# Score banks dealt by turns with work, six of them in the last 24 units, and a projection moved behind the last unit

## The diff under test

The turns are listed in order and only those with work get a bank, where before every own turn had one set aside. From the ninth unit of the last batch row's seventh half on, the turns go through six banks (4, 5, 6 and 1, 2, 3) instead of three. In the last half the values of the half before are weighed at `k` = 0 and 1 instead of 1 and 3, and its heads are copied at `k` = 2 instead of 3. The output projection of `FIRST` moves from `k` = 12 of the last half to behind its last unit, ahead of the last two weighings.

```diff
-def exp_turn(h, e):
-    passed = sum(e >= 2 * (k + 1) for k in OWN_AT) if h < HALVES - 1 else 0
-    return h * (EXPS + OWN_TURNS) + e + passed
...
-def occupant(turn, first, last):
-    p = turn - 3
-    while p >= 0 and p not in EXP_TURNS:
-        h, n = OWN_TURN_AT[p]
-        if own_work(h, n, first, last):
-            return p
-        p -= 3
-    return p if p >= 0 or not first else None
+def own_work(b, h, n):
+    first, last = b == 0, b == B - 1
     return (not last, not last, not first, not last, not last, not first and n == 0, not first, False)[h]
+def turns_in_order():
+    for b in range(B):
+        for h in range(HALVES):
+            for k in range(PAIRS):
+                yield b, h, "exp", 2 * k
+                yield b, h, "exp", 2 * k + 1
+                if k in OWN_AT and own_work(b, h, OWN_AT.index(k)):
+                    yield b, h, "own", OWN_AT.index(k)
+OUT_FROM = TURN_AT[B - 1, HALVES - 2, "exp", 2 * (2 * PAIRS - LEAD)]
+OUT_BANKS = 6
+def turn_bank(n):
+    j = n - OUT_FROM
+    if j < 0 or j % OUT_BANKS < 3:
+        return 4 + (n if j < 0 else OUT_FROM + j % OUT_BANKS) % 3
+    return j % OUT_BANKS - 2
+def earlier_turn(n):
+    if n < OUT_FROM + 3:
+        return n - 3
+    return n - OUT_BANKS if n >= OUT_FROM + OUT_BANKS else None
...
+                if earlier is None:
+                    pe.wait_ge(max_taken, TOTAL_HALVES * PAIRS - (turn_bank(TURN_AT[turn]) < 2))
+                    return
...
-                        if k == 1 or k == 3:
+                        left = (0, 1) if last and h == HALVES - 1 else (1, 3)
+                        if k in left:
                             if h > 0:
-                                weigh_values(b, h - 1, KT - 2 + k // 2)
+                                weigh_values(b, h - 1, KT - 2 + left.index(k))
...
-                        if last and h == HALVES - 1 and k == 12:
-                            pe.wait_ge(max_taken, TOTAL_HALVES * PAIRS)
-                            project_out(FIRST, psum[:, 0, :], LAST_TILES[FIRST])
...
             batch_row(B - 1, False, True)
+            pe.wait_ge(max_taken, TOTAL_HALVES * PAIRS)
+            project_out(FIRST, psum[:, 0, :], LAST_TILES[FIRST])
             for kt in (KT - 2, KT - 1):
                 weigh_values(B - 1, HALVES - 1, kt)
+            pe.wait_ge(probs_ready, TOTAL_HALVES * EXPS)
             turn_quantised(FIRST, psum[:, 1, :], LAST_TILES[FIRST])
             linear(FIRST, psum[:, 2, :], LAST_TILES[FIRST])
-            pe.wait_ge(probs_ready, TOTAL_HALVES * EXPS)
...
-                        if k == 3 and h > 0:
+                        if k == (2 if last and h == HALVES - 1 else 3) and h > 0:
                             copy_heads(b, h - 1)
```

More of the change, by code:

```diff
@@ L111 @@
 OWN_TURNS = len(OWN_AT)
-def exp_turn(h, e):
-    passed = sum(e >= 2 * (k + 1) for k in OWN_AT) if h < HALVES - 1 else 0
-    return h * (EXPS + OWN_TURNS) + e + passed
[L120 to L131, removed]
-    return (not last, not last, not first, not last, not last, not first and n == 0, not first, False)[h]
-def occupant(turn, first, last):
-    p = turn - 3
-    while p >= 0 and p not in EXP_TURNS:
-        h, n = OWN_TURN_AT[p]
-        if own_work(h, n, first, last):
-            return p
-        p -= 3
-    return p if p >= 0 or not first else None
+def own_work(b, h, n):
+    first, last = b == 0, b == B - 1
+    return (not last, not last, not first, not last, not last, not first and n == 0, not first, False)[h]
+def turns_in_order():
[6 more added lines that the diff above has]
+                    yield b, h, "own", OWN_AT.index(k)
+TURNS = list(turns_in_order())
+TURN_AT = {turn: n for n, turn in enumerate(TURNS)}
+OUT_FROM = TURN_AT[B - 1, HALVES - 2, "exp", 2 * (2 * PAIRS - LEAD)]
[9 more added lines that the diff above has]
+    return n - OUT_BANKS if n >= OUT_FROM + OUT_BANKS else None
 def ahead(h, k):
@@ L254, in lead_excess, with ring @@
             return probs[:, m % PAIRS, 0, :]
-        def ring(turn):
-            return psum[:, 4 + turn % 3, :]
+        def ring(b, h, kind, n):
+            return psum[:, turn_bank(TURN_AT[b, h, kind, n]), :]
         qk_loaded, vo_loaded = sem("qk_loaded"), sem("vo_loaded")
@@ L542, in max_half @@
                     mm.then_inc(max_ready, 1)
-            def wait_bank(b, turn, first, last):
-                nb, tb = b + 1, b - 1
[L547 to L570, removed]
@@ L572, in exp_half, with wait_bank @@
-            def exp_half(h, k, n):
+            def wait_bank(turn):
+                if TURN_AT[turn] < 3:
+                    pe.wait_ge(max_taken, LEAD)
+                    return
+                earlier = earlier_turn(TURN_AT[turn])
+                if earlier is None:
+                    pe.wait_ge(max_taken, TOTAL_HALVES * PAIRS - (turn_bank(TURN_AT[turn]) < 2))
+                    return
+                b, h, kind, n = TURNS[earlier]
+                nb, tb = b + 1, b - 1
+                if kind == "exp":
+                    pe.wait_ge(probs_ready, b * ROW_EXPS + h * EXPS + n + 1)
+                elif h == 0:
+                    pe.wait_ge(xT_copied, 2 * nb + n + 1)
+                elif h == 1:
+                    pe.wait_ge(q_copied, 2 * (nb - 1) + n + 1)
+                elif h == 2:
+                    pe.wait_ge(o_copied, 2 * tb + n + 1)
+                elif h == 3:
+                    pe.wait_ge(k_copied, 2 * (nb - 1) + n + 1)
+                elif h == 4:
+                    pe.wait_ge(v_copied, 2 * nb + n + 1)
+                elif h == 5:
+                    pe.wait_ge(xqT_copied, tb + 1)
+                elif h == 6:
+                    pe.wait_ge(f_copied, 2 * tb + n + 1)
@@ L574, in exp_half @@
+            def exp_half(b, h, k, n):
                 slot, qh, kt, head = h // 2, h % 2, 2 * (k // HPS) + n, k % HPS
                 rows = slice(head % 2 * TILE, head % 2 * TILE + EXP_K)
-                nc.tensor.matmul(ring(exp_turn(h, 2 * k + n)), k_stack[rows, slot, head // 2, kt * 128:(kt + 1) * 128],
+                nc.tensor.matmul(ring(b, h, "exp", 2 * k + n), k_stack[rows, slot, head // 2, kt * 128:(kt + 1) * 128],
                                  q_stack[rows, slot, head // 2, qh * HALF:(qh + 1) * HALF], start=True, stop=True)\
@@ L777, in batch_row @@
                                 max_half(mb, mh, mk, n)
-                            wait_bank(b, exp_turn(h, 2 * k + n), first, last)
-                            exp_half(h, k, n)
-                        if k == 1 or k == 3:
+                            wait_bank((b, h, "exp", 2 * k + n))
+                            exp_half(b, h, k, n)
+                        left = (0, 1) if last and h == HALVES - 1 else (1, 3)
+                        if k in left:
                             if h > 0:
-                                weigh_values(b, h - 1, KT - 2 + k // 2)
+                                weigh_values(b, h - 1, KT - 2 + left.index(k))
                             elif not first:
-                                weigh_values(tb, HALVES - 1, KT - 2 + k // 2)
+                                weigh_values(tb, HALVES - 1, KT - 2 + left.index(k))
                         if k >= 5 and k % 2 == 1:
                             weigh_values(b, h, (k - 5) // 2)
-                        if last and h == HALVES - 1 and k == 12:
-                            pe.wait_ge(max_taken, TOTAL_HALVES * PAIRS)
-                            project_out(FIRST, psum[:, 0, :], LAST_TILES[FIRST])
                         if k in OWN_AT:
                             n = OWN_AT.index(k)
[L793 to L796, removed]
+                            if own_work(b, h, n):
+                                dst, half = ring(b, h, "own", n), (n * KT // 2, (n + 1) * KT // 2)
+                                wait_bank((b, h, "own", n))
                                 if h == 0:
@@ L944, in batch_row @@
                                 act.wait_ge(pv_done, (H - 1) * KT + 2 * (k // HPS) + 2)
-                            nc.scalar.activation(probs[:, k, n, :], ring(exp_turn(h, 2 * k + n)), ACT.Exp)\
+                            nc.scalar.activation(probs[:, k, n, :], ring(b, h, "exp", 2 * k + n), ACT.Exp)\
                                 .then_inc(probs_ready, 1)
-                        if k == 3 and h > 0:
+                        if k == (2 if last and h == HALVES - 1 else 3) and h > 0:
                             copy_heads(b, h - 1)
@@ L953, in batch_row @@
                             n = OWN_AT.index(k)
-                            if own_work(h, n, first, last):
-                                src = ring(own_turn(h, n))
+                            if own_work(b, h, n):
+                                src = ring(b, h, "own", n)
                                 if h == 0:
```

## What the kernel has to compute

```python
# x: 4 batch rows, 1024 tokens, 128 features; 16 heads of 8
def proj(W, b):
    return (jnp.einsum('bld,ed->ble', x, W) + b).reshape(B, L, H, hd)
scores = jnp.einsum('bqhd,bkhd->bhqk', q, k) / scale + alibi[None, :, None, :]
attn = jax.nn.softmax(scores, axis=-1)
out = jnp.einsum('bhqk,bkhd->bqhd', attn, v).reshape(B, L, D)
x = _layernorm(x + jnp.einsum('bld,ed->ble', out, Wo) + bo)
x_q = mxfp4_pseudo_quant(x, delta_act)          # blocks of 32, rounded to 4-bit values
w_q = mxfp4_pseudo_quant(weight, delta_w.reshape(-1, 1))
x = _layernorm(x + jnp.einsum('bsd,od->bso', x_q, w_q) + bias)
```

## Baseline

| | |
|---|---|
| time, median of 3 runs | 755.75 us |
| profiled execution: its time, its span | 755.82 us, 754.0 us |
| busy: PE, DVE, ACT, POOL | 686.3 (91%), 658.6 (87%), 600.1 (80%), 194.1 us (26%) |
| granted TensorE clock, mean of the span | 0.947 |
| granted clock, 687 to 700.5 us, 701 to 712 us, 712 to 719.6 us | 1.00, 0.99, 0.50 |
| chain that ended last: PE, DVE, issue, ACT, DMA | 51%, 40%, 3%, 3%, 2% |

### Profiler output for the unedited kernel

One profiled execution on the slowest core, in us unless ns is written; L12 is line 12 of the kernel. 1 busy time (PEld: TensorE's weight loads), 2 busy tenths in 40 slices (PEclk: granted clock), 3 DMA queues, 4 the chain that ended last, 5 costly groups with the idle time before them and its releaser, 6 DMA issues.

```text
span 754.0 us, 12441 instructions
## 1 busy us (share of the span) xinstructions
PE 686.3 (91%) x4501; PEld 170.7 (23%) x4501; DVE 658.6 (87%) x824; ACT 600.1 (80%) x1144; POOL 194.1 (26%) x350
## 2 busy tenths in 40 slices
PE   8989999999999999999899999999899988998751
PEld 4322212222222221222122221222111221122220
DVE  5388999999999999999999999999999999994367
ACT  4477888888888888888888888888888888889710
POOL 2400210320001416350241416441330013511413
PEclk9559999999999999999999999999999999999855
DMA  2740003342051103342062002342061000000401
GB/s 68 190 102 2 16 16 99 99 99 58 16 113 53 41 2 100 100 99 57 16 161 58 17 17 85 99 99 58 16 144 47 16 15 12 7 16 16 119 21 28
DMA packets 39513, 45.13 MB, mean 60 GB/s; under 512 B 7951, under 2 KB 22422, under 8 KB 39453
## 3 DMA queue, kind: packets, MB, share of 16 engines
q1 hardware_dynamic: 38444, 44.02, 22.1%
q10 hardware_dynamic: 1008, 0.33, 0.2%
HBM read 21.60 MB, written 22.74 MB: 59 GB/s over the span
## 4 chain that ended last, share of the span: by engine, by line
PE 51%; DVE 40%; issue 3%; ACT 3%; DMA 2%; POOL 0%; POOLq 0%; SPq 0%; DVEq 0%
DVE neg_max L992 34%; PE psum L592 19%; PE psum L539 17%; PE psum L576 5%; ACT probs L945 2%; PE psum L609 1%; DVE stats L1038 1%; PE psum L628 1%; DMA denom<-head_outputs 1%; DVE denom L1011 1%; PE psum L648 1%; PE psum L720 1%; PE psum L688 1%; PE psum L721 1%; PE psum L656 1%
## 5 line engine op out<-in xcount | busy, mean ns | idle before, releaser
L992 DVE TENSOR_REDUCE neg_max<-psum 128x1 f32<-128x1024 f32 x488 | 577.6, 1216 | 40.0 <-PE psum L539 35.6
L945 ACT ACTIVATE probs<-psum 128x512 f32<-128x512 f32 x1024 | 536.3, 602 | 91.7 <-PE psum L576 91.4
L576 PE MATMUL psum<-q_stack,k_stack 53*128 53x512 bf16 x1024 | 333.3, 387 | 9.9 <-ACT probs L945 5.8
L539 PE MATMUL psum<-k_stack,q_stack 51*128 51x512 bf16 x976 | 289.8, 384 | 29.3 <-DVE neg_max L992 15.9
L592 PE MATMUL psum<-probs,v_stage 128*32 128x512 f32 x2048 | 275.7, 612 | 0.0
L539 PEld LDWEIGHTS psum<-k_stack,q_stack 51*128 51x128 bf16 x976 | 58.5, 94 | 334.2 <-DVE neg_max L992 250.4
L1319 POOL TENSOR_TENSOR shift_parts<-neg_max,zeros 128x16 bf16<-128x16 f32 x32 | 7.0, 220 | 395.7 <-DVE neg_max L992 379.0
L576 PEld LDWEIGHTS psum<-q_stack,k_stack 53*128 53x128 bf16 x1024 | 72.6, 93 | 104.0 <-ACT probs L945 95.6
L592 PEld LDWEIGHTS psum<-probs,v_stage 128*32 128x32 f32 x2048 | 40.8, 108 | 70.8 <-issue 60.4
L1346 POOL TENSOR_TENSOR v_stage<-v_full,bias_all 128x32 f32<-128x32 f32 x128 | 27.1, 251 | 5.8 <-DVE k_parts L1202 5.8
L885 ACT ACTIVATE heads_sb<-psum 128x512 f32<-128x512 f32 x32 | 19.1, 597 | 6.0 <-PE psum L592 5.3
(11 more groups left out here) (133 smaller groups left out, 344.0 us busy)
## 6 DMA issues: line engine op xcount, KB each, us to landing
head_outputs<-heads_sb SPq DMA_DIRECT2D x32, 256.0 KB, 2.0
q_stack<-query_rows SPq DMA_DIRECT2D x30, 192.0 KB, 4.9
k_stack<-key_rows_scratch SPq DMA_DIRECT2D x30, 192.0 KB, 5.9
query_rows<-q_parts SPq DMA_DIRECT2D x18, 256.0 KB
key_rows_scratch<-k_parts SPq DMA_DIRECT2D x18, 256.0 KB
x_res<-in_x SPq DMA_DIRECT2D x4, 512.0 KB, 6.9
x_in<-in_x SPq DMA_DIRECT2D x3, 512.0 KB, 4.6
numer<-head_outputs SPq DMA_DIRECT2D x3, 512.0 KB, 4.7
```

What stands on the lines that cost most here:

```text
L539: mm = nc.tensor.matmul(max_slot(k)[:, kh, :], q_stack[rows, slot, head // 2, q0:q0 + 128], k_stack[rows, slot, head // 2, kh * 512:(kh + ...
L576: nc.tensor.matmul(ring(exp_turn(h, 2 * k + n)), k_stack[rows, slot, head // 2, kt * 128:(kt + 1) * 128], q_stack[rows, slot, head // 2, q ...
L945: nc.scalar.activation(probs[:, k, n, :], ring(exp_turn(h, 2 * k + n)), ACT.Exp)\
L992: nc.vector.tensor_reduce(neg_max[:, h % 2, column:column + 1], max_slot(k), op=ALU.max, axis=AX.XY, negate=True).then_inc(max_taken, 1)
```

## Forecast, written ahead of the run

VectorE's row maxima and ScalarE's exponentials were taken to bound most of the program at nearly one pace, and VectorE's chain the end. 755.75 - 5.8 (tail) - 3.5 (dealing) = about 746.5 us, range 742.5 to 750.5 us.

## Timing with the edit

The edit saved 1.6% of the run time.

The kernel after takes 743.55 us, the median of four runs (741.87 to 744.72 us); the ratio to the kernel before is 0.9844, with a 95% interval of 0.9818 to 0.9869. A fourth run of the kernel before, at 1409.88 us, is left out of its median.

What follows compares the result with a forecast made beforehand.

Steps and rivals of the forecast that it cites:

- The dealing: Main loop, own turns without work: 17 longer waits go, partly hidden by VectorE's own work, about 0.2 us each, 3.5 us.
- The tail: VectorE's first-token chain: the 3.43 us idle goes and the chain starts about 2.4 us earlier, 5.8 us.
- the last head copy comes far earlier and is not the gain: Last half: the copy moves from 723.2 us to about 714 us, but VectorE must still finish the first tokens' chain.
- the projection would start behind the last scores: End of the last half, TensorE: the first tokens' projection runs at about 710.4 us, behind the last scores.
- copying the first tokens' heads one unit earlier helps: Last half: with waits saved by six banks, it brings the first tokens' heads forward, about 2 us in all.
- The way to the other side: Last 24 units: six filled banks make TensorE wait, its clock halves, about 762 us; slower by over 0.2%: 0.05.

Runs made afterwards that it cites:

- run 27: No label of a run: the unchanged kernel before, run 27 times more, took 756.17 to 757.37 us in 14 runs and 751.50 to 754.98 us in 13.

## Looking back

### Why the prediction was right in direction and range, and where it missed a size

The main cause of the measured outcome is the dealing of banks by turns with work, worth 7.3 of the 13.2 us between the two traces. (The tail below is the time from the end of the last row maximum to the end of the span.) Before, an own turn without work, set aside for a projection or the like that this half did not have, passed over one of the three banks that the score tiles go through in turn, so two scores waited for one exponential more, and ScalarE for the scores (0.72 instead of 0.33 us). With the dealing alone undone in the kernel after, the time was 749.93 against 743.55 us, and the last row maximum ended 7.3 us later; with the dealing alone kept, it was 749.11 us, against 755.75 us before.

- **The dealing, put at 3.5 us (17 turns at about 0.2 us), measured 7.3 us.** This is the term that was mis-sized. The prediction took the gap as hidden where VectorE has work of its own, and so counted about half of the 0.39 us of longer wait for each turn; the times at which finished heads are copied, once for each half, show that 15 of the 17 turns cost a full 0.49 us and two nothing. The trace before held the answer: around a free turn ScalarE lost 0.39 us of extra wait and 0.10 us within the four exponentials ahead of it, and VectorE idled there as well (0.53 us at 631.50 us).
- **The tail, put at 5.8 us, measured 5.86 us.** Its makeup also held: VectorE's 3.43 us of idle time before the reciprocal of the late tokens' sums went, the numerators were ready 1.42 us earlier in the tail (26.10 against 24.68 us behind the last maximum), and from there to the residual it took 0.92 us less, with the projection at full clock: 5.77 us. That the size came out so exactly is in part luck. The 0.92 us hangs on the clock: with the dealing alone TensorE stood longer in front of the projection (1.61 against 1.35 us), the projection still ran at full clock, and the tail was 66.98 us. And the kernel before, run 27 times more, took 756.17 to 757.37 us in 14 runs, all with a mean granted clock of 0.947, and 751.50 to 754.98 us in 13, with 0.949 to 0.956. The traced execution, at 755.82 us and 0.947, is of the clock of the longer runs; no trace of a shorter one was taken, so what the tail takes there, and how much less the change gains against it, is open.
- **That the last head copy comes far earlier and is not the gain.** It came 9.5 us earlier in the tail (37.40 against 27.88 us behind the last maximum), and the tail gained 5.86 us, since VectorE had to finish the first tokens first.
- **That the projection would start behind the last scores.** Nearly: in the kernel after TensorE was ready 0.85 us before the numerators. The first tokens' heads were copied 2.54 us earlier in the tail (forecast: about 2 us), but the load of their sums took 5.24 instead of 3.95 us, so that the numerators gained only 1.42 us.
- **That copying the first tokens' heads one unit earlier helps.** No gain shows: with the copy put back the tail was 62.09 against 62.30 us. It is the six banks that bring the numerators forward: these are ready 24.1 to 24.7 us behind the last maximum in the four traces with six banks, and 25.8 to 26.4 us in the four with three, wherever the copy stands.
- **Moving the projection pays only with six banks.** By one trace of each: with the dealing alone the tail was 66.98 us; the moved projection on top of it brought it to 66.61 us, six banks and the early copy on top of it to 64.37 us, and all together to 62.30 us. With three banks ScalarE's waits of 0.33 us run to the end and the projection has to wait for the last score; with six, 26 exponentials run without a wait. The Trainium skill ("Perfetto Trace Analysis", Optimization Strategy) says that the same gap repeating on the engine that should be saturated can mean that there isn't enough PSUM for the next tile; the trace agrees, the 0.33 us gap went with three more banks.
- **The way to the other side, a clock at half in the last units and 3.6 us for a pair.** It did not come with six banks (granted clock 1.00 from 678 to 706 us), but it did with three banks and the values of the half before weighed early: 3.69 us for a pair in the traced execution, and four of ten runs near 756 us. So the risk was real, though by another road than full banks.

The sum came out 2.95 us too high (746.5 against 743.55 us), inside the range of 742.5 to 750.5 us. The dealing's term, 3.8 us too small, more than accounts for that miss; the two traces lie 13.2 us apart, the medians 12.2 us.

### What to carry to other kernels

In a ring of buffers, a turn that is only set aside costs the same as one buffer less for that round: look for long gaps at regular places and count how often they stand, and hold a gap hidden only where the other engine shows no idle time beside it. On an engine that works in order, an operation that waits for a long chain belongs behind the work that does not need it, and the buffers must be deep enough that this work is done by then. When a stage is shortened, ask what the next engine still has to finish: the late heads came 9.5 us earlier, and 5.86 us were gained.

### What was not expected of the hardware

- The granted clock fell without any long stop. With three banks and early weighings TensorE's gaps ahead of the fall were of 0.47 and 0.59 us (busy 2.73 of 4 us), the clock went from 1.00 to 0.50, and did not return in some 20 us during which the records show TensorE busy 3.74 of 4 us. The Trainium skill ("TensorE: Matmul & The Clock Gate", A second HAM failure mode: psum-queue depth-cycling) tells of short idle times between groups of matmuls, in a kernel that cycles through PSUM banks, at which the clock goes to and fro between the two levels; the fall agrees, the return came here only behind the last scores (0.50 from 716 to 720 us, 0.92 from 720 to 724 us).
- The same stall is not always paid in the same coin. Before, TensorE waited 1.35 us for the numerators and the projection ran at half clock (2.05 us); with the dealing alone it waited 1.61 us and the projection ran at full clock (1.13 us), and the clock fell only behind it (1.00 up to 707.5 us, 0.50 from there to 712 us).
- Start-up alone differs by up to 2.6 us between executions of the same opening code: the first head copy is at 76.82 us in the traces of before and after and 2.6 us later in that of the kernel with three banks to the end and the head copy and its weighings at their old place.
